# A cross-attention and mixture-of-experts kernel: GpSimd's sums of the down weights one tick later in the sweep

**Trace summary.** How to read it: one execution, slowest core, us unless ns; L and a number is a source line. 1 busy time by engine, 2 the same in 40 slices (tenths; PEclk the granted TensorE clock), 3 DMA queues, 4 the chain that set the end, 5 groups by cost and what they waited for, 6 DMA issues and landing times.

```text
span 508.9 us, 16151 instructions
## 1 busy us (share of the span) xinstructions
PE 490.7 (96%) x4040; PEld 434.6 (85%) x4040; DVE 467.9 (92%) x1883; ACT 343.4 (67%) x927; POOL 281.4 (55%) x381
## 2 busy tenths in 40 slices
PE   8999999999999999899999999999999999999993
PEld 7788888888888887688888899998999999999992
DVE  5899999999999998789998999998999999999995
ACT  4777888878877788777777778877444444444441
POOL 4226677667777568855544454453544544545454
PEclk9999999999999999999999999999999999999998
DMA  8999999999999999999999999968999999999941
GB/s 305 396 322 332 392 401 407 408 406 391 410 408 403 405 333 312 372 367 411 412 413 409 402 390 372 359 258 310 417 413 417 417 415 417 415 416 414 377 171 70
DMA packets 65607, 189.10 MB, mean 372 GB/s; under 512 B 9582, under 2 KB 9710, under 8 KB 65520
## 3 DMA queue, kind: packets, MB, share of 16 engines
q1 hardware_dynamic: 44352, 120.20, 62.4%
q0 software_dynamic: 20800, 67.65, 33.3%
q10 hardware_dynamic: 368, 0.22, 0.1%
HBM read 114.04 MB, written 78.73 MB: 379 GB/s over the span
## 4 chain that ended last, share of the span: by engine, by line
PE 48%; DVE 10%; issue 4%; POOL 2%; ACT 1%; POOLq 0%; DVEq 0%; ACTq 0%
PE bank L519 11%; PE rd L519 11%; PE bank L497 10%; PE rd L535 6%; PE rd L536 5%; PE rd L526 3%; DVE z_own L1163 2%; DVE z_shared L1163 1%; DVE ggT_a L1152 1%; DVE ggT_b L1153 1%; DVE t L1136 1%; DVE ggT_b L1148 1%; PE bank L370 1%; DVE xe L797 1%; POOL x_rows L1271 0%
## 5 line engine op out<-in xcount | busy, mean ns | idle before, releaser
L674 ACT COPY hT<-bank 128x512 f32<-128x512 f32 x140 | 81.9, 585 | 51.6 <-PE bank L497 50.8
L1271 POOL DMA_INDIRECT x_rows<-xe x64 | 64.5, 1008 | 44.1 <-DVE xe L797 26.6
L519 PE MATMUL bank<-wg_sb,hT 128*128 x560 | 80.3, 287 | 0.4 <-ACT hT L674 0.4
L519 PE MATMUL rd<-wg_sb,hT 128*128 x560 | 80.2, 286 | 0.0
L370 PE MATMUL bank<-cc_sb,xnT 128*128 128x136 f32 x512 | 80.1, 286 | 0.0
L519 PEld LDWEIGHTS bank<-wg_sb,hT 128*128 128x128 f32 x560 | 72.6, 190 | 0.6 <-issue 0.6
L519 PEld LDWEIGHTS rd<-wg_sb,hT 128*128 128x128 f32 x560 | 72.7, 191 | 0.1
L535 PE MATMUL rd<-dn_a,ggT_a 128*128 x140 | 67.1, 479 | 2.7 <-DVE ggT_b L1153 1.9
L370 PEld LDWEIGHTS bank<-cc_sb,xnT 128*128 128x128 f32 x512 | 68.4, 191 | 0.2
L1286 POOL DMA_INDIRECT out_x<-z_shared x41 | 39.8, 972 | 43.0 <-DVE z_shared L1163 38.9
L1163 DVE SCALAR_TENSOR_TENSOR z_shared<-rd,z_shared 128x512 f32<-128x512 f32 x77 | 57.6, 749 | 1.9
(11 more groups left out here) (171 smaller groups left out, 1180.0 us busy)
## 6 DMA issues: line engine op xcount, KB each, us to landing
cc_sb<-in_cc SPq DMA_DIRECT2D x64, 532.0 KB, 7.6
z_shared<-z_rows SPq DMA_DIRECT2D x41, 516.0 KB, 19.9
x_sb<-in_x SPq DMA_DIRECT2D x64, 256.0 KB, 6.7
z_own<-z_rows SPq DMA_DIRECT2D x29, 516.0 KB, 18.4
z_shared<-x_rows SPq DMA_DIRECT2D x36, 260.0 KB, 10.7
z_own<-x_rows SPq DMA_DIRECT2D x34, 260.0 KB, 9.1
z_rows<-pad SPq DMA_DIRECT2D x8, 516.0 KB, 7.2
wg_sb<-in_wg SPq DMA_DIRECT2D x8, 288.0 KB, 6.2
```

The source lines that it names most:

```text
L519: mm = pe.matmul(gu_ps[q % 2][:, 0:GU], hT[:, q % 2, k, :], wg_flat[:, bass.ds(at + k * GU, GU)], start=(k == 0), stop=(k == KD - 1))
L674: act.copy(hT[:, q % 2, :, :], hT_ps[q % 2][:].rearrange("p (k s) -> p k s", k=KD)).then_inc(hT_ready, 1)
L1271: pool.indirect_dma_start(out=x1_rows[:, :], out_offset=rows_at(row, ROW1), in_=row, in_offset=None, bounds_check=ROWS - 1, oob_is_err=Fal ...
```

**Old kernel.**

- median of 3 runs: 511.28 us (510.52 to 511.34)
- profiled execution: 510.71 us, span 508.9 us
- granted TensorE clock, mean: 0.996 of full speed
- PE busy: 490.7 us, 96%
- DVE busy: 467.9 us, 92%
- ACT busy: 343.4 us, 67%
- POOL busy: 281.4 us, 55%

**Computes.**

```python
x = x + _L0_xattn_ref(_layernorm(x, axis=-1), ctx_2048, mask_BxS2_bk0)   # 64 x 128 tokens, 512 features
x = x + _L0_ffn_ref(_layernorm(x, axis=-1), G, gate_w, up_w, down_w, lora_A, lora_B)
...
scores = jax.nn.softmax(jnp.einsum('bsh,he->bse', x, G), axis=-1)
value, indices = jax.lax.top_k(scores, TOPK)          # 2 of 8 experts
...
gate = jax.nn.silu(jnp.einsum('bsh,efh->bsef', x, gate_w))
up = jnp.einsum('bsh,efh->bsef', x, up_w)
out = jnp.einsum('bsef,bse,ehf->bsh', gate * up, w, down_w)
lr = jnp.einsum('bsh,erh->bser', x, lora_A)
out = out + LORA_SCALE * jnp.einsum('bser,bse,ehr->bsh', lr, w, lora_B)
```

**Modification.** The sum of each part whose tick is the last of a batch of four (`t % 4 == 3`) is issued on GpSimd one tick later, where it stands behind that tick's scatter. The sums of ticks 58 and 62 stay. ScalarE's and SyncE's places for the parts, and every wait, are the same as before.

```diff
 SUMS_AT = sorted([*range(TB * 2 + 3, B, TB), B - 6, B - 2])
 assert len(SUMS_AT) == 2 * E
+ADDED_AT = [t + 1 if t % TB == TB - 1 else t for t in SUMS_AT]
...
                 if in_sweep(t, 7) and (t - 7) % TB == 0:
                     gaps((t - 7) // TB)
                     turn_gaps((t - 7) // TB)
-                if t in SUMS_AT:
-                    down_parts(SUMS_AT.index(t))
+                if t in ADDED_AT:
+                    down_parts(ADDED_AT.index(t))
```

**Outcome.** Change in run time: +3.2%.

The changed kernel took 527.07 us (median of 8 runs, 525.63 to 528.54) against 510.93 us for the kernel before in the same rounds: a ratio of 1.0321, 95% interval 1.0306 to 1.0336. The profiled execution of the changed kernel took 524.98 us, span 523.2 us, so the two traces differ by 14.3 us of the 16.1 us between the medians.

A forecast was written before the change was run, and what follows sets the result against it. GpSimd was taken not to bound the sweep, and TensorE to be the bound from the expert blocks to the end. The terms 0.7 + 1.85 + 0.9 gave 3.5 us more: 514.8 us, range 512.6 to 516.2.

The forecast's parts named there:

- the moved sums would cost nothing: Middle of the sweep: no effect expected, since the sums' readers come eight ticks later and GpSimd has idle time.
- The first two terms: End of the sweep: ScalarE's `down_hi(13)` and `down_hi(15)` wait for sums about 1.85 us later, costing 0.7 and 1.85 us.
- the second wait: End of the sweep: `down_hi(15)` on ScalarE waits for its later sum, on the chain, costing all 1.85 us.
- The third term: Start of the expert blocks: TensorE waits for the last sum, 1.85 us later, so the start comes 0.9 us later.
- Nothing behind that gives time back.: After the start of the expert blocks: no lost time is recovered, since TensorE is the bound to the end.

**Why the prediction was wrong.**

The loss has two parts. The sums of the middle of the sweep cost 6.7 us when they alone were moved, the three of its end 8.6 us when they alone were moved; together that is 15.3 of the 16.1 us measured. That it adds up so well is in part luck, since the second figure can be anything from 3.5 to 10 us by its interval. The prediction had 0 for the first and 3.5 for the second.

**The main cause of the miss: a VectorE instruction held beside GpSimd's sum, with no semaphore between them.** The prediction said that in the middle of the sweep the moved sums would cost nothing, since nobody waits for them. It looked at the instructions that read a sum (which come six ticks later and not eight, still far off), and not at those that run beside it. No semaphore waits there. But ten of the 11 sums landed on a small VectorE instruction, the `tensor_scalar` that writes four token numbers per partition from SBUF to SBUF, and that instruction ended only with the sum: mostly 0.87 us in place of 0.17. VectorE had no time to spare. From 100 to 150 us it was busy for 49.15 of the 50 us in the kernel before and for 49.28 in the changed one, while TensorE fell from 49.20 to 46.58. So most batches grew by about 0.74 us, 7.1 us by tile 54 of the 14.3 us between the traces. Moved alone, these 11 sums made 517.93 us of 511.28; with the small instruction taken out of their way the same 11 sums gave 511.87 us against 511.65. And with all sums in their old places and only the small instruction moved beside them, the kernel took 521.71 us.

The Trainium skill, page "SBUF — State Buffer", section "Who interferes with whom", says that VectorE and GpSimd share a pair of SBUF ports under an exclusive lock, that whoever issues first holds it for the whole instruction while the other fully blocks, and that `tensor_scalar` can enter a mode that takes the pair. For the sums the trace agrees: the `tensor_scalar` lasted mostly 0.87 us in the changed kernel and 1.24 us where it began 0.08 us behind the sum, each time to the end of the sum, while the `tensor_scalar` with its input in PSUM stayed at 0.22 or 0.23 us in the 11 cases in which it began beside a sum, and the two `reciprocal` of that stretch at 0.14 and 0.16 on the mean. The runs show which instructions were held and until when; that the port is what held them is the page's explanation, and no run here shows a port.

**The first two terms: ScalarE's waits for two sums at the end, 0.7 and 1.85 us.** These were right. The sums that ScalarE waits for ended 1.81 us later against the sweep. The shift of the tiles grows by 0.88 us from tile 54 to 57, where ScalarE waits 1.76 us for the first, and by 1.69 us from tile 57 to 59, where it waits 2.34 us for the second. The small `tensor_scalar` was held there too, for 0.41 and 1.62 us, but it is not what costs: with it out of the way of these two sums, the changed kernel still lost 3.9 us from tile 54 to 61, in place of 4.2.

**What followed from the second wait.** It left TensorE idle for 1.79 us, and its granted clock then fell to the lower level, with a mean of 0.50 from 210 to 213 us. The shift grows by another 1.6 us from tile 59 to 61, for which the sum had no term; three us of work at half the clock, 1.5 us, is about that. With only the three late sums of the end the clock fell twice, behind pauses of 1.81 and 2.00 us. In the four traces with these sums late, pauses of TensorE of 1.79 to 2.76 us were followed by the lower level, and those of 0.88 to 1.31 us were not.

**The third term: the start of the expert blocks, 0.9 us.** This one was wrong in two places that partly cancelled. The prediction had the last sum end 1.85 us later against the sweep. It ended 11.60 us later where the last tile stood 11.25 us later, so only 0.35 us against the sweep. GpSimd's work up to that sum starts from a VectorE result of an earlier tile, at 202.31 before and 212.07 after, and runs on from there: it moved by 9.76 us and the scatter in front of the sum by 1.8 more, but it did not share the 1.5 us that the tiles lost behind that point. And the prediction took 0.7 us from the last sum to the first block, for which it had no row, and so gave the kernel before some slack. The distance is 1.5 to 1.7 us in all eight traces, 1.59 in the one before: that wait most likely bound the start before the change too. So the first transposes start 11.6 us later, 0.3 us more than the last tile. By the end of the first block the shift is 12.08 us. That the whole growth, 0.83 us, is near the forecast 0.9 is luck; no run shows where the other 0.5 us in the first block comes from.

**"Nothing behind that gives time back."** Nothing did, but the expert blocks lost 2.2 us more between blocks 18 and 72. In the four kernels with the end's sums late the loss was 1.7 to 2.9 us in that stretch, in the three with them in their old places 0.5 to 0.9. It comes in steps of 0.3 to 0.7 us, and at some of them a VectorE copy from SBUF to SBUF ran until GpSimd's scatter beside it ended. Such copies account for only 0.5 us of the 2.2 by their length (25.8 us in place of 25.3), and no run isolated it. The cause of the rest stays open.

**The account.** 7.1 (middle) + 0.9 + 1.7 (waits for buffers) + 1.6 (clock) + 0.8 (start and first block) + 2.2 (blocks) = 14.3 us, the difference of the two profiled runs. The medians differ by 1.8 us more than that. The mean granted clock of the changed kernel's runs was 0.986 to 0.994 against 0.996 for the profiled run of before, so a part of it may be more time at the lower level; that was not shown. The split of the sweep's end into waits and clock is read from the tiles of one trace.

**What to carry to other kernels.**

Before an instruction of GpSimd is moved, look at what VectorE does in the stretch it moves into: beside GpSimd's 1.28 us sum a `tensor_scalar` from SBUF to SBUF, however small, ran until the sum ended, and the profile showed that as a long instruction, not as a wait. Compare the mean length of each group in two traces before you turn to any list of waits. Where TensorE waits at the end of a stage, price a pause of nearly 2 us with the lower clock that may follow it, and measure the distance from the last release to the first matmul rather than trust the releaser that a row names.

**What the runs showed of the hardware.**

- The blocked instruction does not only wait for the instruction it meets. One kernel had only the last three sums late and a third buffer for ScalarE's high parts. There the small `tensor_scalar` of the token numbers began at 197.21, while GpSimd's scatter ran (196.67 to 197.70), and lasted 1.83 us, up to the end of the sum that followed (197.73 to 199.01). In the changed kernel the same happened from 205.62 on, for 1.62 us. The rows of the kernel with the third buffer:

```profile
196.67 1.03 POOL L1275 DMA_INDIRECT x_rows<-xe  x1 [0.70 <-issue]
197.73 1.28 POOL L1281 TENSOR_TENSOR dn_b<-dn_b,dn_hi 128x512 fp32r<-128x512 f32 x1
```

```profile
197.21 1.83 DVE L880 TENSOR_SCALAR xe<-const_sb 128x4 int32<-128x4 f32 x1
```

- A scatter does not hold it in every case. Where the `tensor_scalar` began 0.09 us behind the start of a scatter of 1.03 us (170.14 and 170.05, in the changed kernel with the token numbers one tick earlier), it lasted 0.15 us.

- A `scalar_tensor_tensor` whose two tensor inputs are in SBUF is held as well, in the kernel with the third buffer, up to the end of the sum of 209.60 to 210.87:

```profile
209.36 1.55 DVE L874 SCALAR_TENSOR_TENSOR xe<-lexp,linv 128x8 f32<-128x8 f32 x1
```

- A scatter that stands behind a sum starts 0.17 us after it, one that stands behind the small weight steps 0.7 us after them. So the order of the same instructions changes GpSimd's own length by some 0.5 us in each batch; in the middle of the sweep that was free.
